# Both rows' output projections in one place of TensorE's order, with one residual add

## The diff under test

In TensorE's order the projection of row 0, which stood between the turned maxima and the weighing of row 0, moves to stand with that of row 1, behind the values of the next unit. The two write the two halves of the bank psC. One residual add of 512 columns stands where row 1's stood, and row 0's at the end of VectorE's turn is gone. The semaphore for the projections and that for the new x count units instead of rows, and the scores of row 1 no longer wait for a residual add.

```diff
             def route(u):
-                eng.wait_ge(x2_done, 2 * u + 2)
+                eng.wait_ge(x2_done, u + 1)
...
             def normalise(u, r):
                 row = u * 2 + r
-                need(eng, wo_ps, row - 1)
+                need(eng, wo_ps, u)
...
-            def residual(u, r):
-                eng.wait_ge(wo_ps, u * 2 + r + 1)
+            def residual(u):
+                eng.wait_ge(wo_ps, u + 1)
                 eng.wait_ge(bo_done, u + 1)
-                row = x_all[:, u * 2 + r, :]
-                eng.tensor_tensor(row, psC[:, 0:D], row, ALU.add).then_inc(x2_done, 1)
+                rows = x_all[:, bass.ds(u * 2, 2), :].rearrange("p r d -> p (r d)")
+                eng.tensor_tensor(rows, psC, rows, ALU.add).then_inc(x2_done, 1)
...
                 if on(-2):
-                    residual(i - 2, 1)
+                    residual(i - 2)
...
-                if on(-1):
-                    residual(i - 1, 0)
...
-                    need(eng, x2_done, 2 * (u - 1))
+                    need(eng, x2_done, u - 1)
                 else:
                     need(eng, p_done, 4 * u + 2)
                     eng.wait_ge(k_done, up_to(u + 2, units))
-                    need(eng, x2_done, 2 * (u - 1) + 1)
...
-            def project_out(u, r):
-                eng.wait_ge(oT_done, u * 2 + r + 1)
-                eng.wait_ge(p_done, up_to(4 * (u + 1) + 2 * r + 2, 4 * units))
-                need(eng, x2_done, u * 2 + r)
-                for ch in range(DC):
-                    last = eng.matmul(psC[:, 0:D], oT[:, r, ch, :], w_o[:, ch, :], start=ch == 0, stop=ch == DC - 1)
+            def project_out(u):
+                eng.wait_ge(oT_done, u * 2 + 2)
+                eng.wait_ge(p_done, up_to(4 * (u + 1) + 4, 4 * units))
+                need(eng, x2_done, u)
+                for r in range(2):
+                    for ch in range(DC):
+                        last = eng.matmul(psC[:, r * D:(r + 1) * D], oT[:, r, ch, :], w_o[:, ch, :], start=ch == 0, stop=ch == DC - 1)
                 last.then_inc(wo_ps, 1)
...
                     turn_maxima(i, 1)
-                if on(-1):
-                    project_out(i - 1, 0)
                 if on(0):
                     weigh(i, parity, 0)
...
                 if on(-1):
-                    project_out(i - 1, 1)
+                    project_out(i - 1)
                 if on(0):
                     weigh(i, parity, 1)
```

## The program it belongs to

```python
h = layernorm(x)                                  # (128, 128, 256)
q, k, v = h @ Wq + bq, ctx @ Wk + bk, ctx @ Wv + bv   # 16 heads of 16
p = softmax(q @ k.T * 16 ** -0.5)                 # per batch row and head, 128 x 128
x = x + (p @ v) @ Wo + bo
```

## Baseline

| what | before |
|---|---|
| median of 3 runs | 2008.09 us (2005.6 to 2010.46) |
| profiled execution | 2008.13 us, span 2006.3 us |
| mean granted TensorE clock | 0.956 |
| TensorE matmul busy | 1808.4 us (90%) |
| VectorE busy | 1607.8 us (80%) |
| ScalarE busy | 1115.8 us (56%) |
| GpSimd busy | 871.8 us (43%) |

### Profiler output for the unedited kernel

How to read it: one execution, slowest core, us unless ns; L and a number is a source line. 1 busy time by engine, 2 the same in 40 slices (tenths; PEclk the granted TensorE clock), 3 DMA queues, 4 the chain that set the end, 5 groups by cost and what they waited for, 6 DMA issues and landing times. The chain is left out here.

```text
span 2006.3 us, 66658 instructions
## 1 busy us (share of the span) xinstructions
PE 1808.4 (90%) x23820; PEld 1469.1 (73%) x23820; DVE 1607.8 (80%) x3461; ACT 1115.8 (56%) x2404; POOL 871.8 (43%) x1798
## 2 busy tenths in 40 slices
PE   7999999999689999999999999999996488999996
PEld 6888888888567777777777777777774377778775
DVE  6999999999568999899999999998997344555553
ACT  3333333333167877877778777777775033333343
POOL 4555555555245556556555655565554000000000
PEclk9999999999789999999999999999998688999997
DMA  5610000000000000000000000000000301111111
GB/s 154 173 52 0 0 0 0 0 0 0 11 17 23 17 16 16 21 16 16 16 21 16 16 18 18 16 16 21 16 20 1 102 2 47 44 44 59 60 57 43
DMA packets 59020, 59.37 MB, mean 30 GB/s; under 512 B 11153, under 2 KB 50130, under 8 KB 58834
## 3 DMA queue, kind: packets, MB, share of 16 engines
q1 hardware_dynamic: 58962, 58.58, 9.9%
HBM read 41.77 MB, written 16.79 MB: 29 GB/s over the span
## 5 line engine op out<-in xcount | busy, mean ns | idle before, releaser
L810 DVE TENSOR_REDUCE a_nmax<-a_psM 128x8 bf16<-128x1024 f32 x256 | 311.1, 1215 | 74.4 <-PE a_psM L946 74.3
L740 ACT ACTIVATE a_pT<-a_psE 128x1024 f32<-128x1024 f32 x256 | 248.1, 1021 | 45.0 <-PE a_psE L974 38.5
L750 ACT ACTIVATE a_parts<-a_psO,a_half_rows 128x256 f32<-128x256 f32 x512 | 200.4, 474 | 79.0 <-PE a_psO L986 76.6
L817 DVE RECIPROCAL a_rden<-a_parts 128x256 f32<-128x256 f32 x128 | 222.7, 1740 | 4.3 <-POOL a_parts L653 4.2
L256 ACT ACTIVATE g_ekg<-g_psP,g_nb_kg 128x128 f32<-128x128 f32 x64 | 23.5, 367 | 313.8 <-PE g_psP L411 313.8
L1316 POOL TENSOR_SCALAR f_rs<-f_ss 128x1 f32<-128x1 f32 x32 | 6.1, 191 | 395.6 <-DVE f_ss L1490 327.2
L653 POOL TENSOR_TENSOR a_parts<-a_parts 128x512 f32<-128x512 f32 x128 | 162.3, 1268 | 26.5 <-ACT a_parts L750 26.5
L642 POOL TENSOR_SCALAR a_qz_bf<-a_qz 128x1024 bf16<-128x1024 f32 x64 | 67.7, 1058 | 239.6 <-ACT a_qz L710 218.4
L407 PE MATMUL g_psP<-g_hT,g_w_qkg 128*64 128x128 f32 x1536 | 158.5, 278 | 4.3 <-DMA g_mask_near<-in_mask_near 2.9
L407 PEld LDWEIGHTS g_psP<-g_hT,g_w_qkg 128*64 128x64 f32 x1536 | 143.0, 138 | 25.3 <-issue 20.2
L422 PE MATMUL g_psL<-g_X 64*128 64x128 f32 (+2 forms) x2304 | 159.8, 260 | 1.3 <-DVE g_X L327 1.3
(11 more groups left out here) (202 smaller groups left out, 4230.4 us busy)
## 6 DMA issues: line engine op xcount, KB each, us to landing
x_all<-in_x SPq DMA_DIRECT2D x64, 256.0 KB, 2.8
a_cT<-in_ctx_turned SPq DMA_DIRECT2D x64, 256.0 KB, 2.6
out_x<-x_all SPq DMA_DIRECT2D x16, 1024.0 KB, 5.5
f_w<-in_L_ffn_w SPq DMA_DIRECT2D x2, 1024.0 KB, 9.9
r_idx_b<-scratch_idx SPq DMA_DIRECT2D x1, 1024.0 KB, 5.0
f_idx_b<-scratch_idx SPq DMA_DIRECT2D x16, 64.0 KB, 6.6
g_mask_near<-in_mask_near SPq DMA_DIRECT2D x1, 320.0 KB
a_w_q<-in_L_xattn_Wq SPq DMA_DIRECT2D x1, 256.0 KB, 3.2
```

The costliest lines, as they stand in the source:

```text
L740: eng.activation(pT[:, r, 2 * pair:2 * pair + 2], psE[:, 2 * pair:2 * pair + 2].rearrange("p q (k t) -> p q k t", k=4), ACT.Exp).then_inc( ...
L750: last = eng.activation(parts[:, odd, what], psO[:, odd * 2 * P:(odd + 1) * 2 * P], ACT.Copy, scale=half_rows[:, half:half + 1])
L810: eng.tensor_reduce(out, psM[:].rearrange("p q (k s) -> p q k s", k=4), AX.X, ALU.max, negate=True).then_inc(nmax_done, 1)
L817: eng.reciprocal(rden[:], parts[:, 0, 1]).then_inc(rden_done, 1)
```

## Measured

Change in run time: +2.1%.

The kernel after took 2049.78 us (2048.06 to 2049.92, 4 runs) against 2007.38 us before: a ratio of 1.0208, 95% interval 1.019 to 1.0225. It is slower by 42.4 us, inside the predicted range and 21 us better than the predicted 2071.

The account below looks back on a forecast made before the run. TensorE's fixed order, held up by other engines, was taken to rule each turn; row 0's projection, moved to a stretch without a wait, adds 63 x 1.01 = 64 us to 2008, giving 2072; predicted 2071 us, range 2045 to 2083.

Parts of the forecast that it names:

- The main cause: At the rough scores: without row 0's projection TensorE's wait for narrowed keys grows from 0.36 to about 1.4 us, winning nothing.
- The way to a faster kernel that the prediction named: Narrowing chain and maxima come 1.0 us earlier, the 0.36 us wait goes: about 1990 us; chance of over 0.2% faster 0.05.
- One term: Behind the values: row 0's moved projection lies bare and costs 1.01 us in each of about 63 turns, 64 us.
- One step: At row 1's scores: the single residual add frees them from a wait, but that sets no later start; no gain counted.
- The saving on VectorE: At the residual add: one add instead of two saves VectorE perhaps 0.15 us a turn, setting no later start.

## Looking back

### Why the prediction was right in its direction and too high by 21 us

**The main cause held.** The prediction said that row 0's projection had stood where TensorE waited anyway, ahead of the rough scores (the bf16 products from which VectorE takes the maxima), for the keys that GpSimd narrows, so that taking it away there wins nothing, and that its new place has no wait to hide it. In the traces that wait grew from 0.36 to 1.29 us a turn, while the stretch from the scores of row 1 to the next scores of row 0 grew from 7.34 to 8.21 us. The experiments show it by place: with the weighing of row 0 (its product of weights and values) done twice, 0.87 us a turn more work where the projection had been, the turn stayed at 15.96 us (the kernel took 2056.8 us, 7 us more, all of it behind the cross attention); with the weighing of row 1 done twice, the same work behind the projection's new place, the second half grew by another 0.88 us and the kernel took 2127 us. That the rows were joined costs nothing that could be measured: with the late place kept and the rows counted and added apart the kernel took 2052.5 us, 1.0204 of before against 1.0208. The way to a faster kernel that the prediction named, a narrowing that is drawn forward by the earlier weighing, did not come: from ScalarE's first copy of the queries to the rough scores it took 4.05 us, and 4.04 us before. So the change made the kernel slower because 0.87 us a turn of TensorE's work moved from a wait to a stretch without one.

**One term was mis-sized.** The moved projection was priced at 1.01 us, the distance from its start to the next work. Behind the other projection it added 0.87 us: the eight matmuls take 1.95 us in one piece, where each four took 1.08, and the weighing starts 1.87 us behind their start instead of 1.01 us. That is 0.14 us a turn, about 9 of the 21 us.

**One step was wrong.** The prediction saw that the scores of row 1 no longer wait for a residual add and said that this sets the start of nothing that follows. It did: the scores of row 1 need the bank that row 0's projection was added from, and VectorE came to that add at the end of its turn, so that it ended at 1212.80, after the rough scores had begun. Without the wait the scores follow the rough scores by 0.14 instead of 0.43 us, and the exponentials, the values and the rest of the turn come 0.28 us earlier: 62 turns x 0.28 = 17 us. With row 0's projection left early but written to another bank, and its add kept out of the way of VectorE's maxima, this gain stood alone: the kernel took 1989.84 us, 0.9915 of before (0.9897 to 0.9933), with a turn of 15.09 instead of 15.37 us. With that add left at the end of VectorE's turn, ahead of the next maxima, only part of the gain was left, 1998.6 us.

The clue was in the timeline before: the rows of the scores name 0.21 us of "issue" as their idle time, and the add that had ended 0.12 us ahead of them was not read with them. With the two terms put right the sum is 64 - 9 - 17 = 38 us. Two turns in which TensorE's clock dropped, which the prediction did not foresee, add 2.7 us; under 2 of the 42 us are left for the ends of the loop and the work outside it. Both errors pointed the same way, and the measured time lies less than 5 us above the range's lower end of 2045: that the range held owes something to luck.

**The saving on VectorE** was as small as said: one add of 512 columns takes 0.68 us, two of 256 took 0.41 and 0.42. It lies off the path, as the run with the rows added apart shows.

### What to carry to other kernels

The price of a piece of work in an engine's fixed order is set by its place. A wait that another engine's chain ends hides work put ahead of it up to its own length (here 0.87 us went into a wait of 1.29 us), and the same work in a stretch without a wait costs in full (0.88 us a turn). Before moving work out of such a wait, look where the next wait is that would take it. Joining two results into one bank also changes who must free the bank and when; a bank that came free just as its next writer was due held that writer up by 0.28 us a turn, though the profile called the gap "issue". Another bank for row 0's projection, with its add out of the way, was worth 0.85% of the kernel's time, and the join nothing that could be measured.

### What was not expected of the hardware

In single turns of the kernel after, TensorE's clock dropped during the matmuls of the values. The timeline of such a turn:

```profile
1447.40 0.34 PE L944 MATMUL a_psM<-a_k_bf,a_qz_bf 32*128 32x128 bf16 x6 [1.29 <-POOL a_k_bf L636]
...
1449.22 0.42 PE L944 MATMUL a_psM<-a_k_bf,a_qz_bf 32*128 32x128 bf16 x8 [0.28 <-DVE a_nmax L810]
1450.07 3.36 PE L929 MATMUL a_psE<-a_w_v,a_cT 128*128 128x256 f32 x8 [0.43 <-ACT a_pT L740]
```

Its windows (length; busy time of TensorE, weight loads, VectorE, ScalarE, GpSimd; granted clock; DMA):

```profile
1447.00:1449.00 2.00, 1.54 (x40) 1.30 (x40) 2.00 (x4) 1.46 (x5) 1.72 (x4) 1.00 0.00 0
...
1451.00:1452.00 1.00, 1.00 (x4) 0.74 (x3) 1.00 (x1) 0.00 (x0) 0.92 (x3) 0.50 0.00 0
...
1453.00:1454.00 1.00, 1.00 (x6) 0.80 (x6) 0.31 (x1) 0.53 (x2) 0.00 (x0) 1.00 0.00 0
```

After three waits in a row (1.29, 0.28 and 0.43 us) the granted clock was 0.50, the lower level of 1.2 GHz, and the values took 3.36 instead of 1.99 us; then it was full again. The Trainium skill, "TensorE: Matmul & The Clock Gate", section "What's actually happening", says that the clock is gated by how busy the array has been; the trace agrees as far as these two kernels go, since of 60 turns before the change none is so lengthened, and of 60 after it two are. But the same three waits stand in every steady turn of the kernel after, and 58 of the 60 kept their length. With the weighing of row 0 done twice, where the first wait is 0.42 us, no turn was lengthened. With the weighing of row 1 done twice, where the waits are 1.29, 0.28 and 0.45 us and a turn holds 0.88 us more work, nine of 60 were, for a while every sixth, by 1.3 to 1.4 us; with the rows added apart it was three. So a longer wait at the same place can cost a little more than itself; what picks the turns no run here shows.

In the two runs with a doubled weighing the routed block behind the cross attention took 8 and 14 us longer than in the kernel after (462.5 and 468.4 against 454.3 us) with the same number of matmuls. TensorE's wait called "issue" ahead of the routed block's scores rose from 6.7 to 12.5 and 12.7 us there, which is 6 of the 8 and of the 14 us; the cause stays open.
